# Expert tiles taken block by block, results kept at the rows' own slots, and three steps of the routing moved within a block

## What was changed

Chunks are now of 4, 4, 3, 4 and 1 blocks. A table is made after every block and takes only what is full: 1 tile in a chunk's first block, 8 in a later one, and 14 more in its last, in all 163 tiles. `done` keeps how many tiles of each expert have been taken. The results of a tile are stored at the same rows of `y_dram` that its inputs have in `xs_dram`, so that `y_slots` and its five steps fall away and the gathers use `slots`. Both arrays are now three regions, two of which are used twice. ScalarE fills all of `y_dram` with zeros before its work for the blocks. The tiles of a stage are spread over 14 ticks, the last 45 go one per tick from the last epilogue on, and the four relus of a tile are split over two ticks. In a scan stage the slots of the last block are found after `window_sum` of the next stage, the statistics of y after the first step of the scan, and the logits after the last. The combines of blocks 10 to 15 get buffers of their own.

```diff
-CHUNKS = ((0, 3), (3, 3), (6, 3), (9, 3), (12, 3), (15, 1))
+CHUNKS = ((0, 4), (4, 4), (8, 3), (11, 4), (15, 1))
+REGION_OF = (0, 1, 0, 1, 2)
+NREG = 3
-NT = [2 * G * nb + E - 1 for _, nb in CHUNKS]
+RTILES = [max(G * nb + 1 for n, (_, nb) in enumerate(CHUNKS) if REGION_OF[n] == r) for r in range(NREG)]
+REGION = [128 * k for k in RTILES]
+SPARE = E - 1
+NROWS = [E * rows + 128 * SPARE for rows in REGION]
+QUOTA = [(1 if blk == CHUNKS[CHUNK_OF[blk]][0] else 8) + (14 if blk in LAST else 0) for blk in range(NBLK)]
-TILE_TICKS = {
-    0: ((1, 2, 10), (2, 2, 10), (3, 2, 11)),
-    1: ((4, 2, 10), (5, 2, 10), (6, 2, 11)),
-    2: ((7, 2, 10), (8, 2, 10), (9, 2, 11)),
-    3: ((10, 2, 14), (11, 2, 14), (12, 2, 3)),
-    4: ((13, 0, 31),),
-    5: ((13, 31, 15),),
-}
-COMBINE = {5: (0, 1), 6: (2,), 8: (3, 4), 9: (5,), 11: (6, 7), 12: (8,), 13: (9, 10, 11, 12, 13, 14)}
-REST = (15,)
+PER_BLOCK = {0: 9, 1: 8, 2: 11, 3: 12, 4: 8, 5: 8, 6: 11, 7: 12, 8: 8, 9: 11, 10: 12, 11: 8}
+COMBINE = {5: (0, 1), 6: (2, 3), 9: (4, 5), 10: (6, 7), 12: (8, 9, 10), 13: (11, 12, 13, 14, 15)}
+OWN = 10
+TICK_OF = [s * TICKS + STEP0 + 14 * k // n for s, n in PER_BLOCK.items() for k in range(n)]
+DENSE0 = len(TICK_OF)
+TICK_OF += [FINAL * TICKS + STEP0 + k for k in range(NTILES - DENSE0)]
-OUT, HIDDEN, RELU, OUTPUT, DONE = 1, 2, 3, 4, 5
+X_AT = at_stage(1, 1)
+HIDDEN_AT = at_stage(2, 2)
+RELU_A_AT = at_stage(3, 3)
+RELU_B_AT = at_stage(4, 3)
+OUTPUT_AT = at_stage(5, 4)
+DONE_AT = at_stage(6, 5)
+STORE_AT = at_stage(7, 6)
+def epilogue_ticks(s):
+    return (5, 8, 9, 12) if s == FINAL else (STEP0 + 10, STEP0 + 15, STEP0 + 15, STEP0 + TB)
...
@@ store_tile, SP
+                before = [m for m in range(n) if REGION_OF[m] == REGION_OF[n]]
+                if before and i == TILE0[CHUNKS[n][0]]:
+                    sp.wait_ge(s_cmb, 4 * G * (CHUNKS[before[-1]][0] + CHUNKS[before[-1]][1]))
                 sp.wait_ge(s_yo, i + 1 + SEED2)
-                sp.dma_start(y_dram[128 * i:128 * (i + 1), :], y_out[:, q, :]).then_inc(s_give[q], 16)
+                sp.dma_start(tile_rows(y_dram, i), y_out[:, q, :]).then_inc(s_give[q], 16)
...
@@ ScalarE, ahead of its first work for the blocks
+            for r in range(NREG):
+                for row in range(0, NROWS[r], 2048):
+                    k = min(16, (NROWS[r] - row) // 128)
+                    act.dma_start(y_dram[r][row:row + 128 * k, :].rearrange("(k p) d -> p k d", p=128),
+                                  zeros[:, :].unsqueeze(1).to_broadcast([128, k, D])).then_inc(s_yzero, 16)
...
@@ TensorE, body
                         if t == STEP0 + TB:
+                            logits(blk)
                             values_cols(s)
...
-                        if t == 0:
-                            if scan:
-                                pe.wait_ge(s_cen, s + 1)
+                        if t == 1 if scan else t == 0:
                             y_to_rows(blk)
-                        if t == EPI_LOGITS:
+                        if t == e_logits and not scan:
                             logits(blk)
...
@@ VectorE, body
                 def place(p):
+                    if scan and p == 3:
+                        stats_attn(blk)
                     if blk is not None and p < 4 * TB:
                         epilogue(p, blk)
-                    if ended is not None and p % 2 == 0 and p // 2 < N_TAB - 1:
-                        table(ended, p // 2)
+                    if blk and p % 2 == 0 and p // 2 < N_TAB - 1:
+                        table(blk - 1, p // 2)
...
                     if scan and t == 1:
                         window_sum(s)
-                    if blk is not None and t == 1:
-                        stats_attn(blk)
-                    if scan and t == 1:
+                        if s:
+                            slots_of(blk - 1)
                         build_system(s)
...
-                    if blk is not None and j == TB:
+                    if blk is not None and j == TB and (not scan or s == FINAL - 1):
                         slots_of(blk)
-P_SCALE, P_RES, P_STATS, P_AGGR, P_MOD, P_SHIFT = 4, 8, 16, 24, 40, 48
+P_SCALE, P_RES, P_STATS, P_AGGR, P_MOD, P_SHIFT = 10, 14, 22, 30, 46, 54
```

More of the change, by code:

```diff
@@ new lines, with at_stage @@
+COMBINE = {5: (0, 1), 6: (2, 3), 9: (4, 5), 10: (6, 7), 12: (8, 9, 10), 13: (11, 12, 13, 14, 15)}
[3 more added lines that the diff above has]
+TICK_OF += [FINAL * TICKS + STEP0 + k for k in range(NTILES - DENSE0)]
+TILE_AT = {u: i for i, u in enumerate(TICK_OF)}
+assert len(TILE_AT) == NTILES and TILE0[14] < DENSE0 + 9
+def at_stage(sparse, dense):
+    return {u + (dense if i >= DENSE0 else sparse): i for u, i in TILE_AT.items()}
@@ new lines @@
+X_AT = at_stage(1, 1)
[5 more added lines that the diff above has]
+STORE_AT = at_stage(7, 6)
+READY = {0: 0, 1: 0, **{blk: (blk - 2) * TICKS + 14 for blk in range(2, NBLK)}}
+LOAD_AT, WEIGHTS_AT = {}, {}
+for _i, _u in enumerate(TICK_OF):
+    LOAD_AT.setdefault(max(_u - 6, min(_u - 1, READY[TILE_BLK[_i]])), []).append(_i)
+    WEIGHTS_AT.setdefault(max(_u - 2, min(_u - 1, READY[TILE_BLK[_i]])), []).append(_i)
@@ L210, in adaln_block_kernel @@
         x_word = sb("x_word", [128, NTILES], U32)
[L211 to L215, removed]
+        slot_f = sb("slot_f", [128, 2, G])
         xg = sb("xg", [128, RING, D])
@@ L357, in adaln_block_kernel @@
         s_give = [sem(f"s_give{q}") for q in range(RING)]
-        s_yc = [[sem(f"s_yc{b}_{g}") for g in range(G)] for b in range(2)]
+        s_yc = [[sem(f"s_yc{b}_{g}") for g in range(G)] for b in range(2 + NBLK - OWN)]
         s_cmb = sem("s_cmb")
@@ L463, in _ @@
                     u = s * TICKS + t
[L464 to L481, removed]
+                    if s == 0 and t == 0:
+                        for early in sorted(w for w in LOAD_AT if w < 0):
+                            for i in LOAD_AT[early]:
+                                load_tile(i)
+                    for i in LOAD_AT.get(u, ()):
+                        load_tile(i)
+                    for i in WEIGHTS_AT.get(u, ()):
+                        load_weights(i)
+                    if u in STORE_AT:
+                        store_tile(STORE_AT[u])
+                    if s <= FINAL and t in (10, 14, 18) and s == FINAL or t == 10:
+                        if s <= FINAL and (t - 10) // 4 < len(comb):
+                            store_result(comb[(t - 10) // 4])
                 if s < FINAL:
@@ L484, in _ @@
                     rows_stored(s + 1)
-                if s <= FINAL and len(comb) > 1:
-                    store_result(comb[1])
-            for blk in COMBINE[FINAL + 1][3:] + REST:
+                    if len(comb) > 1:
+                        store_result(comb[1])
+            for blk in COMBINE[FINAL + 1]:
                 store_result(blk)
@@ L600, in scatter @@
             def scatter(blk, ks=range(2)):
-                b = blk % 2
+                b, n = blk % 2, CHUNK_OF[blk]
+                before = [m for m in range(n) if REGION_OF[m] == REGION_OF[n]]
+                if before and blk == CHUNKS[n][0]:
+                    pool.wait_ge(s_xTp, TILE0[CHUNKS[before[-1]][0] + CHUNKS[before[-1]][1]])
                 pool.wait_ge(s_h2r, blk + 1)
@@ L644, in _ @@
                     fill(LAST[blk - 1])
-                for nxt in COMBINE.get(s + 1, ())[0:2]:
+                for nxt in COMBINE.get(s + 1, ()) if s + 1 <= FINAL else ():
                     gather(nxt)
@@ L653, in _ @@
             fill(NCH - 1)
-            for blk in COMBINE[FINAL + 1] + REST:
+            for blk in COMBINE[FINAL + 1]:
                 gather(blk)
@@ L750, in tile_cols, with relu @@
                 act.activation(x_T[:, i % 2, :], ps_x[:, 0:128], ACT.Copy).then_inc(s_xT, 1)
[L752 to L756, removed]
+            def relu(i, half):
+                if half == 0:
+                    expert[0] = expert_of(i)
+                    act.wait_ge(s_h1, i + 1 + SEED2)
+                    act.wait_ge(s_y, i + 1)
+                e = expert[0]
+                for f in (0, 1) if half == 0 else (2, 3):
                     m = act.activation(hid[:, i % 2, f, :], ps_h[:, i % 2, 128 * f:128 * (f + 1)], ACT.Relu,
                                        bias=b1_sb[:, e, f:f + 1])
-                m.then_inc(s_hid, 1)
+                if half:
+                    m.then_inc(s_hid, 1)
             def tile_out(i):
@@ L1288, in slots_of @@
                 dve.wait_ge(s_sel, N_SEL * blk + 3)
-                rows = slice(G * blk, G * blk + G)
-                dve.tensor_reduce(slot_f[:, :, rows], sel[:, :, :, :], AX.X, ALU.add).then_inc(s_sel, 1)
+                dve.tensor_reduce(slot_f[:, :, :], sel[:, :, :, :], AX.X, ALU.add).then_inc(s_sel, 1)
                 dve.wait_ge(s_sel, N_SEL * blk + 4)
-                dve.tensor_copy(slots[:, :, rows], slot_f[:, :, rows]).then_inc(s_slot, 1)
-            def table(n, place):
-                i = TABLE_ORDER[place]
```

(30 more changed lines are left out.)

285 lines of the change are left out of this document (142 added, 143 removed).

## The program it belongs to

```python
h = _layernorm(x) * (1 + ca) + sa
# attention: for i in 64..255, one after the other
#   alpha = softmax(q_i . [the last 64 values, 0]);  v_i = sum(alpha * values)
#   v_i becomes the newest of the 64 values
# y = tanh(v) * feature + feature, then layer norm with ln_g, ln_b
x = x + ga * attention(h)
h = _layernorm(x) * (1 + cb) + sb
# experts: logits = h @ router_w + router_b; the two largest of 8, softmax over them
#   out += gate_e * (relu(h @ W1[e] + b1[e]) @ W2[e] + b2[e])
x = x + gb * experts(h)
```

## Baseline

| what | value |
|---|---|
| median of 3 runs | 1027.82 us |
| the profiled execution | 1026.25 us, its span 1024.3 us |
| busy PE, PEld, DVE, ACT, POOL | 692.6, 614.0, 653.4, 445.0, 411.9 us |
| matmuls on PE, instructions in all | 8094, 26663 |
| expert tiles | 170: 31 in each of the first five chunks, 15 in the last |
| DMA moved | 107.39 MB, mean 105 GB/s |
| chain that ended last | PE 46%, DVE 24%, POOL 7%, SP's queue 7%, issue 6%, ACT 6% |

### One profiled run, no edit

How to read it: one execution, slowest core, us unless ns; L and a number is a source line. 1 busy time by engine, 2 the same in 40 slices (tenths; PEclk the granted TensorE clock), 3 DMA queues, 4 the chain that set the end, 5 groups by cost and what they waited for, 6 DMA issues and landing times.

```text
span 1024.3 us, 26663 instructions
## 1 busy us (share of the span) xinstructions
PE 692.6 (68%) x8094; PEld 614.0 (60%) x8094; DVE 653.4 (64%) x3280; ACT 445.0 (43%) x1541; POOL 411.9 (40%) x575
## 2 busy tenths in 40 slices
PE   2227223269697887878796959788797964998860
PEld 2116122158577676767685858667686953898750
DVE  6492555985858686787968586887677675031033
ACT  0332211326363555545372726355564732565440
POOL 6491144722030514533332533351463236742064
PEclk9556655669888888889696979788898996899995
DMA  9940000134141434434343614243463532766552
GB/s 173 141 122 17 0 21 21 38 80 131 38 134 48 127 94 115 115 100 118 80 119 85 169 42 142 67 132 107 111 175 78 137 94 68 218 191 192 152 148 57
DMA packets 116381, 107.39 MB, mean 105 GB/s; under 512 B 15985, under 2 KB 88625, under 8 KB 116242
## 3 DMA queue, kind: packets, MB, share of 16 engines
q1 hardware_dynamic: 104242, 84.30, 33.0%
q0 software_dynamic: 9920, 20.34, 6.7%
q10 hardware_dynamic: 2080, 1.05, 0.3%
HBM read 75.22 MB, written 27.26 MB: 100 GB/s over the span
## 4 chain that ended last, share of the span: by engine, by line
PE 46%; DVE 24%; POOL 7%; SPq 7%; issue 6%; ACT 6%; DMA 3%; ACTq 0%; POOLq 0%; DVEq 0%
PE ps_h L975 14%; PE ps_y L993 10%; PE ps_wide L928 6%; SPq L399 3%; PE ps_y L994 2%; PE ps_wide L950 2%; PE ps_wide L943 2%; POOL yc L630 2%; DVE prod L1439 2%; PE ps_x L968 2%; PE ps_scan L908 2%; POOL x_sb L581 2%; DVE col L1446 2%; ACT hid L757 2%; PE ps_wide L872 1%
## 5 line engine op out<-in xcount | busy, mean ns | idle before, releaser
L975 PE MATMUL ps_h<-x_T,w_cur 128*128 128x128 f32 x1360 | 206.1, 299 | 10.1 <-issue 5.9
L975 PEld LDWEIGHTS ps_h<-x_T,w_cur 128*128 128x128 f32 x1360 | 180.8, 206 | 37.9 <-issue 27.2
L757 ACT ACTIVATE hid<-ps_h,b_sb 128x128 f32<-128x128 f32 x680 | 195.3, 378 | 7.6 <-issue 7.1
L993 PE MATMUL ps_y<-w_sb,hid 128*128 x1360 | 184.2, 279 | 19.0 <-ACT y_out L765 18.3
L993 PEld LDWEIGHTS ps_y<-w_sb,hid 128*128 128x128 f32 x1360 | 166.7, 193 | 24.3 <-issue 24.1
L630 POOL DMA_INDIRECT yc<-y_dram,y_slots x128 | 123.5, 965 | 135.1 <-DMA out_dram<-yc 56.4
L593 POOL TENSOR_TENSOR rstd<-mv,eps_t 128x4 f32<-128x4 f32 x32 | 6.4, 200 | 380.6 <-DVE mv L1164 301.6
L609 POOL DMA_INDIRECT xs_dram<-h_rows,slots x128 | 129.2, 1009 | 46.0 <-issue 43.3
L744 ACT ACTIVATE wgt<-cross 128x1 f32<-128x1 f32 (+3 forms) x192 | 61.9, 322 | 117.7 <-DVE cross L1451 60.3
L1437 DVE SCALAR_TENSOR_TENSOR prod<-wgt,cross 128x1 f32<-128x1 f32 (+3 forms) x192 | 33.1, 172 | 122.0 <-ACT wgt L744 119.5
L968 PE MATMUL ps_x<-ident,xg 128*128 128x128 f32 x170 | 52.0, 306 | 66.6 <-ACT x_T L750 53.1
(11 more groups left out here) (220 smaller groups left out, 1354.7 us busy)
## 6 DMA issues: line engine op xcount, KB each, us to landing
w_cur<-in_L_ffn_W_dram SPq DMA_DIRECT2D x170, 256.0 KB
xg<-xs_dram SPq DMA_DIRECT2D x170, 64.0 KB
y_dram<-y_out SPq DMA_DIRECT2D x170, 64.0 KB
x_sb<-in_L_attn_feature_dram SPq DMA_DIRECT2D x32, 128.0 KB, 10.7
out_dram<-yc SPq DMA_DIRECT2D x64, 64.0 KB
ring_rows<-v_rows SPq DMA_DIRECT2D x48, 64.0 KB
w_sb<-in_L_ffn_W_dram SPq DMA_DIRECT2D x8, 256.0 KB, 4.5
xs_dram<-h_rows,slots POOLq DMA_INDIRECT x128
```

The source lines that it names most:

```text
L757: m = act.activation(hid[:, i % 2, f, :], ps_h[:, i % 2, 128 * f:128 * (f + 1)], ACT.Relu, bias=b1_sb[:, e, f:f + 1])
L975: m = pe.matmul(ps_h[:, i % 2, 128 * f:128 * (f + 1)], w1_cur[:, i % WRING, 128 * f:128 * (f + 1)], x_T[:, i % 2, :], start=True, stop=True)
L993: pe.matmul(ps_y[:, 0:128], hid[:, i % 2, f, :], w2_sb[:, e, f, :], start=(f == 0), stop=False)
```

## Forecast, written ahead of the run

Bound: in scan stages a serial chain over VectorE, ScalarE and TensorE; in the tail TensorE by tiles, at the very end GpSimd's gathers. Sum: 1027.8 - 45 (scan stages) - 35 (tail) + 57 (fill) = 1005 us, range 960 to 1048.

## Timing with the edit

The kernel now needs 6.7% more time.

| | before | after |
|---|---|---|
| median | 1027.51 us (4 runs, 1026.31 to 1028.6) | 1097.58 us (4 runs, 1095.54 to 1103.13) |
| ratio | | 1.0675, 95% interval 1.0651 to 1.07 |
| span of the profiled execution | 1024.3 us | 1095.5 us |
| busy PE, PEld, DVE, ACT, POOL | 692.6, 614.0, 653.4, 445.0, 411.9 us | 694.4, 609.0, 662.5, 439.6, 400.0 us |
| DMA moved | 107.39 MB | 126.92 MB |

The kernel is 70 us slower, and no engine works much longer (the most is VectorE, 9 us more): most of the 71 us between the two spans is waiting. The line of the page for the queue of ScalarE's transfers shows the one thing that grew, 2080 packets and 1.05 MB before. Its columns are packets, MB and share of the 16 DMA engines.

What follows compares the result with a forecast made beforehand.

Steps and rivals of the forecast that it cites:

- the term of 45 us for the scan stages: Twelve scan stages: work moved off the chain's start and tiles spread over 14 ticks save about 45 us.
- The fill as a cost of ScalarE's time: Before ScalarE's first block work: issuing 21.8 MB at 320 GB/s holds it 68 us, about 50 too long; 57 taken.
- The strongest way to the other side: Start: fill at 150 GB/s takes 145 us, costs 127, rest saves 80: 1075 us; slower by over 0.2% had 0.23.
- The spread of tiles as a gain of 2 us per stage: Scan stages: eight to twelve tiles over 14 ticks, not packed, give some 2 us, less VectorE's cost for every block's table.
- The moved slots and statistics as 2 us per stage: Stage start: slots with wait (about 1.3 us) and statistics of y (1.25 us) placed later take about 2 us off.
- The tail as 35 us: After the scan stages: 8 tiles fill the last epilogue, 37 remain (86 us), gathers start earlier; tail 35 us lower.

## Looking back

### Why the prediction was wrong

Predicted were 1005 us, a gain of 23; measured were 1097.6 us against 1027.5, a loss of 70.

The main cause of the loss is ScalarE's zero fill of `y_dram`. ScalarE is held for as long as its queue takes to issue 21.8 MB of fills: the first activation for the blocks began at 146.33 us in place of 103.95. With the same fills issued by SP the kernel took 1055.6 us, 42.0 us less. Two more causes were shown by their cure. With four pairs of result buffers in place of two it took 1078.5 us, 19.1 us less. With the fill on SP and those buffers it took 1040.9 us, and with a third hidden buffer on top of both 1021.8 us, 19.2 us less again. The three cures together bring 75.8 us, more than the loss of 70.1; with them the change is a gain of 0.7%.

But the fill was in the forecast, and priced too high. The sum was 45 us off in twelve scan stages, 35 off in the tail and 57 on for the fill. The two timelines, cut at the end of every stage, show this in its place: the fill put 42.4 us on; the stretch from the first blocks to the end of the last scan stage grew by 39.6 us (7.9 in the first three blocks and scan stage 0, 31.7 in the eleven stages behind) where 45 were to go; the tail lost 11.5. The step that failed is therefore the term of 45 us for the scan stages. It makes up 85 of the 93 us between forecast and result and has the wrong sign, because it counted work moved off the chain and put the waits that the new order makes at nothing. The tail was 24 us too good, and the fill, 15 us too dear, hid some of both.

Point by point:

- **The fill as a cost of ScalarE's time: right, its size too large.** The prediction took about 50 us, from 68 us of issue at 320 GB/s less 18.7 us of slack, and raised it to 57 in case stores are slower. The trace after shows 57.12 us for 19 fills of 1 MB or a little under, about 345 GB/s, and 42.4 us behind the old start. That the issuer is held at the pace of the transfers was right, but the two averages that it was read from did not show it: 0.82 us a transfer for those of 256 KB and 0.87 for those of 128 KB would fit a fixed price per transfer as well, and by that one the 21 fills would take 18 us and cost nothing. The single transfers of the kernel before decide it: the first twelve loads of 128 KB took 0.35 to 0.46 us each to issue, and from the fourteenth on they took 0.8 to 1.8 us, most about 1.0. After, the first fill took 0.40 us, and from the third on each took 2.8 to 3.3 us. The strongest way to the other side, a fill at the 150 GB/s of the slow loads, did not happen: writes of 512 bytes from one tile of zeros ran at the pace of the fast loads. The Trainium skill (Trainium Kernel Development and Optimization, Key Constraints) says that transfers issued by several engines share the same 16 DMA engines and that issuing from several only saves the sequencer's issue time. The trace agrees that the transfer is no faster from another queue (63.62 us on SP for all 21), and here that saved issue time is the whole 42 us, because it belonged to an engine on the chain.
- **The gathers' order in GpSimd: not seen.** The prediction read the new list of combines only as the same work at other stages. But stages 5 and 6, and 9 and 10, now combine two blocks each, back to back. With two result buffers the gather of block 3 waits for the store of block 1, which SP issues only at the end of the stage; GpSimd takes its instructions in order, and the `rstd` that ScalarE needs for the next block stood 15.0 us and then 10 us of gathers behind it, in stage 10 behind a wait of 28.1 us. These two stages took 69.1 and 73.4 us; with buffers of their own 61.2 and 64.0.
- **The spread of tiles as a gain of 2 us per stage: right in sign for stages with 8 tiles, wrong for the full ones.** The thin stages did fall, from 54.6 to 58.6 us down to 50.5 to 54.1. In stages with 11 or 12 tiles nearly every tick holds a tile, and the longer distances made the first relus wait five to seven times a stage, 1.2 us on the mean, for the output matmuls of the same tick, with the chain's exponential behind them. The prediction did not count how many tiles the two hidden buffers must carry when a tile's relus are split over two ticks and its output moves from the fourth tick behind its place to the fifth. A third buffer took 16.3 us off the six full stages. It was not the spread itself: with all tiles packed at the old distances the kernel took 1121.2 us, 24 us more.
- **The moved slots and statistics as 2 us per stage: did not come.** The 1.25 us of statistics left the start of the stage but came back between the first two steps, which lie 2.4 us apart in place of 1.3 in the stages read. The freed time at the start was waited away for the cross scores, which the first step of the chain needs (3.67 us in one stage), behind the last tile's output matmuls and 1.55 us of issue. Over eleven stages the time from the window's maximum to the first step rose from 103.8 to 115.3 us where I had it fall. With the slots, statistics and logits back at their old places the kernel took 1095.4 us, no difference that the runs can tell.
- **The tail as 35 us: 11.5 us came.** The tiles did move into the last epilogue, and the tile work ended 14 us sooner after the last scan stage (147.2 us behind its end in place of 161.3). But I had the gathers of blocks 11 to 14 run under the last tiles and gave them no price. They wait for all 39 tiles of their chunk: the timeline has GpSimd idle for 59.24 us until 1037.51 us, and then come the 40 gathers of five blocks, 1.25 us apart, 50 us in one row, of which only the first 20 us lie under tiles. GpSimd did set the end, as forecast, but with these 50 us, which were not in the sum. This is read from the trace; no run changed it.

```profile
1037.51 0.99 POOL L659 DMA_INDIRECT h_T<-y_dram,slots  x1 [59.24 <-DMA y_dram<-y_out]
1038.80 0.98 POOL L659 DMA_INDIRECT h_T<-y_dram,slots  x1 [0.31 <-issue]
```

What stays open: even with the three cures the eleven stages took 604.7 us against 611.2 before, not the 45 us less over twelve stages that I had forecast. Each schedule that took the last tile's output off the start of the next stage (packed tiles, a spread over 12 ticks, the old distances) shortened that start by 24 to 29 us over eleven stages and lengthened the steps by as much or more. The traces point to one more wait, in SP, which no run tried to cure. In all three schedules the fourth step of a stage (from the fourth exponential to the fifth) took 52 to 55 us over the eleven stages, against 27 to 32 us in the other changed kernels: 23 to 25 us more, most of what the start had given. In that step ScalarE waits for TensorE's work on the stage's first tiles. TensorE's first matmuls with the first tile's weights come 2.7 to 3.4 us after SP issues these weights, and SP does so 1.8 to 8.2 us after the first step in these three schedules; in the others it is, outside stages 7, 10 and 11, between 3 us before and 2.4 us after it. The same wait is in stage 7, which has 12 tiles and still took 61.6 us with all three cures, where stage 3, also with 12, took 57.2: 4.2 of the 4.4 us between them are its fourth step, 5.87 in place of 1.71 us. Here SP, in its fixed order, first issues the stores of the second block that was combined in the stage before, which wait for that combine (the kernel with the three cures; SP, then TensorE, then ScalarE):

```profile
555.06 2.50 SPq L441 DMA_DIRECT2D ring_rows<-v_rows  x4
560.08 2.71 SPq L447 DMA_DIRECT2D out_dram<-yc  x4
564.18 0.35 SPq L473 DMA_DIRECT2D xg<-xs_dram  x1
564.76 0.33 SPq L479 DMA_DIRECT2D w_cur<-in_L_ffn_W_dram  x1
...
567.75 2.04 PE L1019 MATMUL ps_h<-x_T,w_cur 128*128 128x128 f32 x8 [5.00 <-issue]
...
570.05 0.28 ACT L785 ACTIVATE x_T<-ps_x 128x128 f32<-128x128 f32 x1 [4.09 <-PE ps_x L1012]
```

In stage 3 of the same kernel no such store stands there, and the weights go out 1.3 us after the first step in place of 5.3. That SP's order causes this is argued from these rows and not shown. In the packed schedule TensorE's granted clock was lower too (0.74 to 0.76 in the stages with 8 tiles, against 0.83 to 0.89), and what that cost was not separated. The 7.9 us of the first three blocks and scan stage 0, which now holds 9 tiles, were not examined either.

### What to carry to other kernels

A transfer costs its issuer as long as its queue takes to accept it (here 0.4 us for the first MB and about 3 us for each later one), so bulk fills belong on the engine whose next work is latest, however short the list of instructions looks. When a change moves work in engines that take their instructions in order, ask for every wait in the new order what stands behind it, and what that would hold up; this holds for the engine that issues the transfers too. When you forecast a gain from shorter work on a chain, give the waits a term of their own. When distances in a software pipeline grow, count the tiles in flight again: each buffer that is now reused in the tick in which its last reader runs turns into a wait, and shows only in the stages that are full.

### What the runs showed of the hardware that was not expected

The fill from SBUF to DRAM in rows of 512 bytes, all read from one 64 KB tile, ran at about 340 GB/s: 21.8 MB in 63.62 us of issue on SP, as fast as the 320 GB/s of the 256 KB loads before. My strongest way to the other side had allowed for less than half of it. On ScalarE only the first transfer let the issuer off at once (0.40 us); from the third on each of about 1 MB held it for 2.8 to 3.3 us, and landed some 9 us after its issue.

The fill disturbed next to nothing that ran beside it. With SP as issuer the blocks' first activation began at 105.86 us, 1.9 us behind the kernel before, and the stretch of the first three blocks and scan stage 0, whose first 37 us then lay beside the fill, took 119.2 us, against 119.3 in the kernel after, where all fills had been issued before it began.

The same work took different times by TensorE's granted clock, which changes between its two levels, 2.4 and 1.2 GHz, within a stage: stage 1, with one schedule in three kernels, took 49.7, 50.5 and 52.4 us at a mean of 0.88, 0.84 and 0.76 of the full clock.
